# The interaction tower of a recommender: the x0 diagonal by way of DRAM, and four table lookups on TensorE

### Which function is being tuned?

```python
# ids [2048, 39]; tbl_f [1000 .. 125000, 16]; dense_ctx [2048, 16]; all float32
e = jnp.stack([tbl_f[ids[:, f]] for f in range(39)], axis=1)   # [2048, 39, 16]
X0 = Xi = e
for W in (W0, W1):                                # W0 [39*39, 128], W1 [39*128, 128]
    z = jnp.einsum('bmd,bnd->bdmn', X0, Xi).reshape(B, 16, -1)
    Xi = jnp.einsum('bdp,po->bod', z, W)          # [2048, 128, 16]
    res.append(Xi)
z = jnp.sum(jnp.concatenate(res, axis=1), axis=-1)          # [2048, 256]
h = jnp.concatenate([z, dense_ctx], axis=1)
y = relu(relu(h @ W_top1 + b_top1) @ W_top2 + b_top2) @ W_top3
```

### Which lines change?

Fields 21, 23, 25 and 27 are no longer gathered. Their tables lie in SBUF as 125 rows of 8 table rows; ScalarE and VectorE make a one-hot of id // 8 (`take_distance`, `make_high`), TensorE multiplies it with the table (`look`), and VectorE selects one of the 8 rows with a one-hot of id % 8 and adds (`choose`). The other 35 gathers of each tile are written out for all 16 tiles without a loop, with no copy of the indices and no barrier; each tile has a buffer of its own among four. The diagonal is no longer turned by TensorE: the reordered rows of a tile are written to DRAM and read back with sample and dim on the partitions (`write_rows`, `read_rows`), and ScalarE writes the whole tile's diagonal in 4 instructions (`fill_diagonal`). The moments of a chunk are summed in one burst into four banks instead of two rounds into two. The top layers share the bank of the turns, and TensorE waits for the previous result at the end of each superblock. The loops of ScalarE and VectorE cover two superblocks.

```diff
-MOMENTS_AT = {3: 0, 5: 1}
-DIAG_AT = 1
-DIAG_LAG = 3
+MOMENTS_AT = 2
+TILE_SUBS = TILE_CHUNKS * SUBS
+DIAGONAL_AT = 3
 TOP_AT = {(4, 1): 0, (4, 4): 1, (CHUNKS, 1): 2, (CHUNKS, 5): 3}
 TOP_AT_LAST = {(4, 1): 0, (4, 4): 1, (6, 1): 2, (6, 5): 3}
 TURNS_AT = 3
 CIN2_AT = 1
 CIN2_STEP = -(-FIELDS // (GROUPS * (TILE_CHUNKS - 1) - CIN2_AT))
-GATHERED = FIELDS * 16
+LOOKED = (21, 23, 25, 27)
+LOOKS, LOOK_STEP = len(LOOKED), 2
+LOW = 8
+HIGH = 1000 // LOW
+GATHERS = [f for f in range(FIELDS) if f not in LOOKED]
+GATHERED = len(GATHERS) * 16
+DISTANCE_AT, HOT_AT = 1, 5
+LOOK_AT, CHOOSE_AT = 1, 5
...
-        ids_sb = sb("ids_sb", [P, 2 * N_SUPER + 2, FIELDS], I32)
-        idx_sb = sb("idx_sb", [P, 2, 2, FIELDS], I32)
+        ids_sb = sb("ids_sb", [P, TILES, FIELDS], I32)
+        looked_sb = sb("looked_sb", [HIGH, LOOKS, LOW * DIM])
+        high_sb = sb("high_sb", [P, 1])
+        low_sb = sb("low_sb", [P, LOW], I32)
+        low_ids = sb("low_ids", [P, TILES, LOOKS], I32)
+        low_hot = sb("low_hot", [P, TILES, LOOKS, LOW])
+        wide_ids = sb("wide_ids", [P, 2, LOOKS * TILE], I32)
+        distance = sb("distance", [P, LOOKS * TILE], BF16)
+        high_hot = sb("high_hot", [P, LOOKS * TILE])
+        chosen = sb("chosen", [P, LOOKS, LOW, DIM])
...
+        x0t = sb("x0t", [P, TILE_SUBS, FIELDS])
+        diag = sb("diag", [P, TILE_SUBS, HALF_SAMPLES, MOMENTS])
...
-        mom_ps = ctx.enter_context(nc.psum_tensor("mom_ps", [P, HALVES, 512], F32))
-        diag_ps = ctx.enter_context(nc.psum_tensor("diag_ps", [P, 512], F32))
+        mom_ps = ctx.enter_context(nc.psum_tensor("mom_ps", [P, MOM_ROUNDS, HALVES, 512], F32))
         turn_bank = ctx.enter_context(nc.psum_tensor("turn_bank", [P, 512], F32))
-        top_ps = ctx.enter_context(nc.psum_tensor("top_ps", [P, 2, SUPER], F32))
+        top_ps = turn_bank[:, :].rearrange("p (j b) -> p j b", j=2)
         turn_ps = turn_bank[:, :].rearrange("p (d b) -> p d b", b=TILE)
-        mom_banks = [mom_ps[:, h, :] for h in range(HALVES)]
-        first_turn_ps = [bank.rearrange("p (d b) -> p d b", b=TILE) for bank in (turn_bank[:, :], cin1_ps[1][:, :], *mom_banks)]
+        look_ps = turn_bank[:, :].rearrange("p (f c) -> p f c", f=LOOKS)
+        mom_banks = [mom_ps[:, r, h, :] for r in range(MOM_ROUNDS) for h in range(HALVES)]
...
+            def load_wide(tile, t):
+                at_least(sp, distance_done, tile - 1)
+                sp.dma_start(wide_ids[:, t, :], looked_ids[bass.ds(tile, 1)].to_broadcast([P, LOOKS * TILE])
+                             ).then_inc(wide_loaded[t], 16)
+            load_wide(0, 0)
+            sp.dma_start(high_sb[:, :], high_const).then_inc(look_loaded, 16)
+            sp.dma_start(low_sb[:, :], low_const).then_inc(look_loaded, 16)
+            sp.dma_start(looked_sb[:, :, :], looked_tables).then_inc(look_loaded, 16)
+            load_wide(1, 1)
...
+            def write_rows(tile):
+                sp.wait_ge(rows_done, QUARTERS * (tile + 1))
+                sp.dma_start(turned_rows[bass.ds(tile, 1)].rearrange("o b d m -> (o b) d m"),
+                             rows[:, :, 0, :]).then_inc(x0t_written, 16)
+            def read_rows(tile):
+                sp.wait_ge(x0t_written, 16 * (tile + 1))
+                at_least(sp, diag_done, HALF_SAMPLES * tile)
+                sp.dma_start(x0t[:, :, :], turned_rows[bass.ds(tile, 1)].rearrange(
+                    "o (j b) d m -> (o b d) j m", b=SUB_SAMPLES)).then_inc(x0t_loaded, 16)
+            write_rows(0)
             rotate(0, 0)
+            read_rows(0)
             rotate(0, 1)
             def superblock(s):
                 start = isinstance(s, int) and s == 0
                 for k in chunk_range(s):
+                    new_rows = k % TILE_CHUNKS == 3 and not (is_last(s) and k >= TILE_CHUNKS)
+                    if new_rows:
+                        write_rows(2 * s + k // TILE_CHUNKS + 1)
                     for ahead in rotated(k, start, is_last(s)):
                         rotate(s, k + ahead)
+                    if new_rows:
+                        read_rows(2 * s + k // TILE_CHUNKS + 1)
+                    if k % TILE_CHUNKS == 3 and not is_last(s):
+                        load_wide(2 * s + k // TILE_CHUNKS + 2, k // TILE_CHUNKS)
...
-            nc.gpsimd.memset(diag[:, 0], 0.0).then_inc(ones_ready, 1)
-            nc.gpsimd.memset(diag[:, 1], 0.0).then_inc(ones_ready, 1)
-            def superblock(s, b):
-                for t in range(2):
-                    for f in range(FIELDS):
-                        pool.indirect_dma_start(
-                            out=emb[:, b, t, f * DIM:(f + 1) * DIM], out_offset=None, in_=tables[f],
-                            in_offset=bass.IndirectOffsetOnAxis(ap=idx_sb[:, b, t, f:f + 1], axis=0),
-                        ).then_inc(gathered[t], 16)
-            def before_next(s):
-                for t in range(2):
-                    pool.wait_ge(gathered[t], GATHERED * (s + 1))
-                pool.wait_ge(idx_ready, s + 2)
-                at_least(pool, rows_done, 2 * QUARTERS * s)
-                pool.wait_ge(waited_ready, s + 1)
-                nc.gpsimd.tensor_tensor(waited[:, 1:2], waited[:, 0:1], waited[:, 0:1], ALU.add).then_inc(waited_ready, 1)
-            nc.gpsimd.memset(waited[:, :], 0.0).then_inc(waited_ready, 1)
-            pool.wait_ge(waited_ready, 1)
-            pool.wait_ge(idx_ready, 1)
-            superblock(0, 0)
-            before_next(0)
-            with pool.Fori(0, N_SUPER // 2 - 1) as pair:
-                superblock(2 * pair + 1, 1)
-                before_next(2 * pair + 1)
-                superblock(2 * pair + 2, 0)
-                before_next(2 * pair + 2)
-            superblock(N_SUPER - 1, 1)
+            pool.wait_ge(ids_loaded, 16)
+            for tile in range(TILES):
+                s, t = tile // 2, tile % 2
+                at_least(pool, rows_done, QUARTERS * (tile - EMB_TILES + 1))
+                for f in GATHERS:
+                    pool.indirect_dma_start(
+                        out=emb[:, s % 2, t, f * DIM:(f + 1) * DIM], out_offset=None, in_=tables[f],
+                        in_offset=bass.IndirectOffsetOnAxis(ap=ids_sb[:, tile, f:f + 1], axis=0),
+                    ).then_inc(gathered[s % 2][t], 16)
...
+            def take_distance(tile, t):
+                act.wait_ge(wide_loaded[t], 8 * (tile - t) + 16)
+                at_least(act, high_done, tile)
+                nc.scalar.activation(distance[:, :], wide_ids[:, t, :], ACT.Abs, bias=high_sb[:, :]
+                                     ).then_inc(distance_done, 1)
+            def repeat_rows(s, b, t, quarter):
+                act.wait_ge(gathered[b][t], GATHERED // 2 * (s - b) + GATHERED)
+                act.wait_ge(looked_done, 2 * s + t + 1)
...
+                at_least(act, x0t_written, 16 * (2 * s + t))
...
+            def fill_diagonal(tile, i):
+                act.wait_ge(x0t_loaded, 16 * (tile + 1))
+                at_least(act, mom_sum, HALVES * MOM_ROUNDS * TILE_CHUNKS * tile)
+                nc.scalar.mul(diag[:, :, i, 0:FIELDS], x0t[:, :, :], mask_sb[:, i:i + 1]).then_inc(diag_done, 1)
...
+                        if g == MOMENTS_AT and before:
+                            for r in range(MOM_ROUNDS):
+                                store_moments(c - 1, k1, r)
+                        if k % TILE_CHUNKS == 0 and g == DISTANCE_AT and looks_ahead(s, k):
+                            take_distance(2 * s + k // TILE_CHUNKS + 1, (k // TILE_CHUNKS + 1) % 2)
+                        if k % TILE_CHUNKS == 0 and DIAGONAL_AT <= g and not (is_last(s) and k == CHUNKS):
+                            fill_diagonal(2 * s + k // TILE_CHUNKS, g - DIAGONAL_AT)
...
-            def fill_diagonal(c, k):
-                dve.wait_ge(diag_sel, c + 1)
-                at_least(dve, mom_sum, HALVES * MOM_ROUNDS * (c - 1))
-                fields = diag_ps[:, :SUBS * FIELDS].rearrange("p (j m) -> p j m", m=FIELDS)
-                shape = [P, SUBS, HALF_SAMPLES, FIELDS]
+            def make_high(tile):
+                dve.wait_ge(distance_done, tile + 1)
+                at_least(dve, look_sum, tile)
+                nc.vector.tensor_scalar(high_hot[:, :], distance[:, :], LOW / 2, None, ALU.is_lt).then_inc(high_done, 1)
+            def choose(tile, b, t):
+                dve.wait_ge(look_sum, tile + 1)
+                at_least(dve, looked_done, tile)
+                shape = [P, LOOKS, LOW, DIM]
                 nc.vector.tensor_tensor(
-                    diag[:, k % 2, :, :, 0:FIELDS], fields.unsqueeze(2).to_broadcast(shape),
-                    mask_sb[:, :].unsqueeze(1).unsqueeze(3).to_broadcast(shape), ALU.mult,
-                ).then_inc(diag_done, 1)
-            def take_indices(s, b):
-                nc.vector.tensor_copy(idx_sb[:, b], ids_sb[:, bass.ds(2 * s, 2), :]).then_inc(idx_ready, 1)
+                    chosen[:, :, :, :], look_ps.rearrange("p f (x d) -> p f x d", d=DIM),
```

(164 more changed lines are left out.)

10 lines of the change are left out of this document (1 added, 9 removed).

### What did one profiled run look like?

The page is one execution under the profiler, slowest core; times in us unless marked ns, Lnnn a source line. Parts: engine busy times, 40 slices in busy tenths (PEclk is TensorE's granted clock), DMA queues, the critical chain, the costliest instruction groups (busy, mean ns, idle before and its releaser), DMA issues.

```text
span 949.7 us, 17647 instructions
## 1 busy us (share of the span) xinstructions
PE 829.5 (87%) x6688; PEld 755.7 (80%) x6688; DVE 359.7 (38%) x526; ACT 255.1 (27%) x411; POOL 625.0 (66%) x638
## 2 busy tenths in 40 slices
PE   0029488998999999999998999999999999999998
PEld 0028477888887988989897988889897988889886
DVE  3005234443443344444444344444444444444420
ACT  2021212313232323223242323223242423232222
POOL 7777777777777677777777677777776777700000
PEclk9999779999999899999999999989999999999999
DMA  7214133232323233232323232332323232322200
GB/s 219 32 29 105 34 88 74 69 94 46 90 52 93 54 83 80 71 79 65 88 59 92 44 94 68 82 75 59 87 59 92 51 101 56 85 72 76 76 1 1
DMA packets 58669, 68.27 MB, mean 72 GB/s; under 512 B 20101, under 2 KB 30349, under 8 KB 58450
## 3 DMA queue, kind: packets, MB, share of 16 engines
q1 hardware_dynamic: 38626, 61.97, 21.9%
q0 software_dynamic: 19968, 5.15, 7.0%
HBM read 10.15 MB, written 0.01 MB: 11 GB/s over the span
## 4 chain that ended last, share of the span: by engine, by line
PE 71%; POOL 9%; issue 6%; DVE 3%; ACT 1%; DMA 0%; DVEq 0%; ACTq 0%; POOLq 0%
PE cin_ps L542 35%; PE cin_ps L569 16%; POOL emb L293 9%; PE mom_ps L557 8%; PE top_ps L583 3%; PE top_ps L592 3%; PE turn_bank L521 2%; PE diag_ps L528 2%; DVE diag L471 2%; PE top_ps L599 1%; DVE pairs L461 1%; PE mom_ps L671 0%; PE top_ps L584 0%; ACT rows L333 0%; DMA emb<-in_tbl,idx_sb 0%
## 5 line engine op out<-in xcount | busy, mean ns | idle before, releaser
L293 POOL DMA_INDIRECT emb<-in_tbl,idx_sb x624 | 622.2, 997 | 195.2 <-issue 191.9
L542 PE MATMUL cin_ps<-w_sb,pairs 117*128 117x128 f32 (+1 forms) x3584 | 492.4, 284 | 35.3 <-DVE diag L471 20.7
L542 PEld LDWEIGHTS cin_ps<-w_sb,pairs 117*128 117x128 f32 (+1 forms) x3584 | 448.3, 198 | 53.9 <-issue 25.3
L461 DVE TENSOR_TENSOR pairs<-cols,slots 117x512 f32<-117x512 f32 (+1 forms) x256 | 177.8, 694 | 440.9 <-PE cin_ps L542 373.0
L569 PE MATMUL cin_ps<-moments,w_sb 128*128 128x128 f32 x1248 | 205.4, 289 | 0.3 <-ACT moments L355 0.3
L355 ACT COPY moments<-mom_ps 128x640 f32<-128x640 f32 x128 | 88.6, 692 | 394.2 <-PE mom_ps L557 385.4
L569 PEld LDWEIGHTS cin_ps<-moments,w_sb 128*128 128x128 f32 x1248 | 165.5, 193 | 18.3 <-issue 15.6
L461 DVE TENSOR_TENSOR pairs<-slots 117x512 f32<-117x512 f32 x192 | 132.9, 693 | 103.4 <-PE cin_ps L542 101.5
L557 PE MATMUL mom_ps<-diag,x_sb 64*128 64x160 f32 x1024 | 106.3, 327 | 14.2 <-ACT moments L355 13.4
L557 PEld LDWEIGHTS mom_ps<-diag,x_sb 64*128 64x128 f32 x1024 | 74.9, 189 | 30.3 <-ACT moments L355 13.8
L521 PE MATMUL turn_bank<-ident_sb,rows 128*117 128x128 f32 x244 | 38.6, 282 | 67.5 <-ACT rows L333 66.8
(11 more groups left out here) (48 smaller groups left out, 100.3 us busy)
## 6 DMA issues: line engine op xcount, KB each, us to landing
slots<-cols SPq DMA_DIRECT2D x704, 78.0 KB
emb<-in_tbl,idx_sb POOLq DMA_INDIRECT x624
w_sb<-in_w SPq DMA_DIRECT2D x1, 2496.0 KB, 14.1
moments<-in_pair_w SPq DMA_DIRECT2D x1, 819.0 KB
top1a_sb<-in_w_top1a SPq DMA_DIRECT2D x1, 512.0 KB, 14.4
top_sb<-in_w_top SPq DMA_DIRECT2D x1, 512.0 KB, 14.4
dense_sb<-cols SPq DMA_DIRECT2D x8, 64.0 KB, 2.3
ids_sb<-in_ids SPq DMA_DIRECT2D x1, 351.0 KB, 3.0
```

The source lines that it names most:

```text
L293: pool.indirect_dma_start(out=emb[:, b, t, f * DIM:(f + 1) * DIM], out_offset=None, in_=tables[f], in_offset=bass.IndirectOffsetOnAxis(ap= ...
L461: nc.vector.tensor_tensor(pairs[:r, nk % PAIR_BUFS, :], slot[a][:r], slot[b][:r], ALU.mult).then_inc(pairs_done, 1)
L542: last = mm(cin1_ps[k % 2][:, j * OUT:(j + 1) * OUT], pairs[:r, (GROUPS * k + g) % PAIR_BUFS, j * P:(j + 1) * P], w0_sb[:r, g, :], start=( ...
```

### How long did it take before?

| what | before |
| --- | --- |
| median of 3 runs | 947.55 us (946.32 to 953.57) |
| the profiled execution | 951.47 us, span of the core 949.7 us |
| TensorE (PE) busy | 829.5 us (87%), granted clock 0.973 of full |
| GpSimd (POOL) busy | 625.0 us (66%), 638 instructions |
| VectorE (DVE) busy | 359.7 us (38%) |
| ScalarE (ACT) busy | 255.1 us (27%) |
| PE busy, 100:200 us | 78.64 of 100 us |
| PE busy, 700:800 us | 96.43 of 100 us |

### What was predicted before the run?

The prediction took waits following the first four tiles' gathers to bound the kernel up to 215 us, then TensorE, 96% busy. From 947.5 us it took 21 for the start and 16 for the steady part: 910 us, between 893 and 932.

### Faster or slower?

Change in run time: +5.2%.

The changed kernel took 998.26 us (median of 4 runs, 996.69 to 999.07) against 948.16 us before (4 runs): a ratio of 1.052, interval 1.047 to 1.056. It is 50 us slower, where 38 us less were forecast; 998 lies far outside of 893 to 932.

A forecast was written before the change was run, and what follows sets the result against it.

The forecast's parts named there:

- The lookup of a tile hides behind 35 gathers: Each tile's wide id load, four matmuls and three VectorE steps were claimed to hide behind 35 gathers, with no wait priced.
- The round trip should stay hidden: Rows through DRAM each tile: 14 us over 16 engines, against more than 20 us before the first moments needing it.
- The estimate of its load on the DMA engines: Rows through DRAM: 4096 pieces of 156 bytes a tile at the gathers' rate, 53 ns each, 14 us over 16 engines.
- ScalarE, in order, holds up x1 and the turns: Slower case: DRAM traffic delays rotated copies and diagonal, 5 us a tile, 990 us; slower by over 1% had 0.04.
- The start: First four tiles: 16 of 156 gathers fall away, 20 us, plus about 2 us of barrier; TensorE takes over 21 earlier.
- The steady part: The 735 us behind the start: minus transposes and diagonal waits, plus lookup matmuls and superblock-end waits; net minus 16 us.
- the burst of moments: Steady part: summing a chunk's moments in one burst was said to give little, with no size named.
- The transposes of the diagonal: Steady part on TensorE: 29.0 us busy, some 20 of them on the chain behind 215 us, to be saved.
- TensorE's idle stretches at the ends of superblocks: Steady part: TensorE's waits for the result at superblock ends, claimed to add 4 us.
- The lookup's matmuls: Steady part on TensorE: four a tile at 0.33 us, 1.3 us for each of 12 tiles, adding 15 us.

### Why was the prediction wrong?

**The main cause.** The changed kernel is 50 us slower because SyncE issues two of the new transfers last, behind 11 rotation DMAs of 0.79 us each: the broadcast ids of the next lookup and the read of the rows for the diagonal, whose write to DRAM stands only just ahead of them. ScalarE stops for them in its program order (188.8 us in 14 waits for the ids); with it stop the hidden layers and x1 that TensorE needs. With the id load issued two chunks earlier the kernel took 923.75 us instead of 998.26, and with the write and read of the rows one chunk earlier as well 874.71 us, with the same traffic. So these places in the order cost 123.6 us, and the rest of the change is worth -75.5 us (950.24 to 874.71 us, on the same chip). In those 123.6 us is what the small pieces of the round trip added to the late id load (1.2 us more to issue and 1.5 us more to land, in the median); with both transfers early the same traffic cost nothing.

The time of a tile shows it. In the window from 200 to 860 us of each profile, TensorE's instructions a microsecond, with 418 instructions a tile before (6688 / 16) and 410 after (6560 / 16), give:

| kernel | PE instructions in 660 us | us a tile | PE clock |
| --- | --- | --- | --- |
| before | 5213 | 52.9 | 0.98 |
| the change | 4716 | 57.4 | 0.91 |
| ids two chunks earlier | 5222 | 51.8 | 0.96 |
| and the rows one chunk earlier | 5540 | 48.8 | 0.98 |

**"The lookup of a tile hides behind 35 gathers": the step that failed.** The forecast set the id load, the matmuls and VectorE's steps against GpSimd's time alone and gave them no wait. The lookup's parts sit in the programs of four other engines, at fixed places, and ScalarE stood at the first of them for 13.5 us a tile, in 14 tiles, before the ids came. The load is short (3.4 to 7.3 us from issue to landing); what the forecast left out is when SyncE gets to issue it, and that ScalarE's other work stands behind it. With the load issued two chunks earlier that wait was gone, and 74.5 us with it.

**"The round trip should stay hidden": failed for the same reason.** The forecast gave it more than 20 us between its start and the first moments that need it. But the write went out 18 us after the rows were ready (with the ids early: rows done at 410 us, write issued at 428 us), since SyncE was waiting at, and then issuing, the rotations; and the read stood behind 11 more. With the ids early this cost 49 us, from 923.75 to 874.71 us once the write and the read were issued a chunk earlier too. The estimate of its load on the DMA engines was too high rather than too low. Two kernels with early ids, one without the round trip (span 873.6 us) and one with it, issued early (872.3 us), differ by 61,920 packets. They raise the share of the queue that SyncE's DMAs use from 26.1% to 36.8%, which is 93 us times 16 engines, or 24 ns each and not 53; with the rise of the gathers' queue beside them, from 6.2% to 8.8%, it is 30 ns.

The page "DMA: Bandwidth & Descriptors" of the Trainium skill (Specifications) wants 512 bytes or more a piece for the full rate. These pieces have 156 bytes, and the trace agrees that they are costly for their bytes: 9.6 MB beside 72.8 raise the DMA share from 0.31 to 0.46 in the window from 200 to 860 us, without and with the round trip. Yet the time stays at 874.7 us: the DMA engines had the room. Its "Rules for kernel authors" say to issue a DMA early and wait late, and that spreading DMAs over several issuing engines saves only the sequencer's issue time. The runs agree with the first by 123.6 us. The spreading no run here shows; SyncE's issue time was 17% of the chain in the changed kernel.

**"ScalarE, in order, holds up x1 and the turns": right engine, wrong reason.** The counter-case named 990 us, near to the 998 measured, but for traffic that delays the rotated copies and the diagonal, with a chance of 0.04. That 990 lies near 998 is luck: with all of that traffic and another order the kernel took 874.71 us, and VectorE waited no longer for the copies (57.9 us, against 59.4 without the round trip). A stop by order alone had not been priced at all.

**The start: right, and hidden.** Gathers were forecast to end their hold on the chain at about 193 us instead of 215. In the kernel without the round trip and with early ids the last gather on the chain landed at 192.3 us (before: 215.1). With the round trip, issued early, the chain names gathers up to 238.3 us, but TensorE was busy for 47.92 of the 48 us from 192 us on, so they no longer held it up. In the changed kernel the chain leaves the gathers at 101 us already, and soon runs through SyncE's rotations to the first late id load, issued at 132 us.

**The steady part: mis-sized.** The forecast summed -16 us. Without the two misplaced transfers the kernel is 75.5 us under before; less some 22 for the start, that is about -53. The mis-sized term that a run shows is the burst of moments, said to give little: from the kernel with both transfers early (874.71 us), with the moments in two rounds again, the time rose to 900.14 us, so the burst gives 25.4 us. The forecast gave no working for it. TensorE's waits for the moments' banks were short before (13.4 us, 12.6 of them once at the start); the gain is in TensorE's own time. Two bursts of 0.74 us became one of 1.29, and one slower step behind it (0.64 instead of 0.45 us) instead of two: 0.38 us in each of 64 chunks, 24 us. The page "TensorEngine Tiling (Array Packing)" of the Trainium skill (Key Properties) says that a change of tiling mode drains TensorE. The moments use 64 rows and their neighbours 117 to 128, and the 0.19 us at each return agrees.

The transposes of the diagonal, priced at 20 us of the chain, are the second such term. The kernel before has them in its chain once a chunk:

```profile
585.99 1.01 PE cin_ps L542 x8
587.00 0.37 PE diag_ps L528 x4
587.37 0.64 PE cin_ps L569 x4
588.01 0.89 PE cin_ps L542 x8
588.90 0.45 PE cin_ps L569 x4
```

The first three pieces take 2.02 us, the last two, the same work without transposes, 1.34. That is 0.68 us a chunk and not 0.37, or by estimate 36 us in the 53 chunks behind 215 us, 16 more than forecast. Against it stand TensorE's idle stretches at the ends of superblocks, priced at 4 us: five of 1.4 to 1.9 us before became five of 3.4 to 3.8 us with both transfers early, 9 us more; what releases TensorE there the profile does not show. With these three terms the forecast's -16 becomes about -52, near the -53 measured. The lookup's matmuls were priced well (15 us; 15.7 us busy in the kernel with both transfers early). The transposes were not taken out by themselves in any run.

### What carries over to other kernels?

A new transfer's price is not its bytes or its latency alone: look up where its issue stands in the issuing engine's program, what that engine waits for and issues ahead of it (here 11 x 0.79 us), and where the consumer stands in its own program. The id load and the round trip, issued behind the rotations, cost 123.6 us, more than the 75.5 us that the rest of the change gave. And group small matmuls of another row size together: here each switch back cost 0.19 us of TensorE's time that no wait shows.

### What did the runs show of the hardware that was not expected?

- Issuing a DMA of 39 rows of 2 KB takes SyncE 0.743 us (0.79 with the gap to the next), so 11 of them fill 8.7 of the 12 us or so of a chunk. The id load's issue took 1.52 us (median) where it stood right behind the diagonal's read of 2048 small pieces, and 0.37 us in the kernels where it did not.
- The small pieces were cheap: 24 to 30 ns of a DMA engine for each packet of the round trip, and with write, read and id load issued early no measurable time in the whole kernel.
- A stop of ScalarE of 14 us cost TensorE more than its own wait of 5.9 us: the granted clock was 0.55 over the next 15 us. Over the window from 200 to 860 us it was 0.91 in the changed kernel and 0.98 in the one without the stops.
